# Node work every two gather slots in place of three, and dense units over 62 slots in place of 56

## Chip, cores and metric

The kernel runs on one core of one Trainium2 chip. The metric is the device time of one execution in microseconds (us). Before the change it is 1921.27 us, the median of three runs (1915.48 to 1932.33 us).

## What is computed

Two graph networks on one graph of 6250 nodes (128 features each) and 100000 edges, which are sorted by `dst`, with a layer norm after each. Cut to what matters:

```python
# layer 0: a message per edge, summed per target node
ef  = (relu(edge_attr @ We1 + be1) @ We2 + be2) * sigmoid(ts * Wt + bt)
msg = relu(concat([x[src], ef]) @ Wn1 + bn1) @ Wn2 + bn2
x   = layernorm(x + segment_sum(msg, dst) + x)
# layer 1: two rounds of mean aggregation
inv_deg = 1 / max(deg, 1)
y = relu((segment_sum(x[src], dst) * inv_deg) @ Wr0 + br0 + x @ Wo0)
z =      (segment_sum(y[src], dst) * inv_deg) @ Wr1 + br1 + y @ Wo1
out = layernorm(x + z)
```

## The kernel before, in words

The edges are cut into 196 groups of 512. The kernel has three phases: phase 0 is layer 0, and phases 1 and 2 are the two aggregation rounds of layer 1. The change is in phases 1 and 2 alone.

The rows `x[src]` lie in a table in HBM. GpSimd (POOL) fetches them with indirect DMAs (L653, into `rows`), four per group, 128 rows each: 784 in phase 0. In phases 1 and 2 only the last 76 groups are fetched so, which makes 304 gathers per phase. The first 120 groups have targets and sources so spread that it is cheaper to treat them as small dense matrices. Their sums are made in 72 **dense units** per phase: VectorE (DVE) writes 0/1 masks `OS` and `OD` (L1502, L1508), TensorE (PE) turns them into a piece of the adjacency matrix (`make_tiles`, L1258), ScalarE (ACT) copies it to `abuf` (L902), and PE multiplies it with the features, split into three bf16 parts, `x` and `x3l` in the rows (`use_tiles`, L1273). After every 12 units DVE adds the sums to `acc_a` (L1877).

The order is written by hand as 76 **slots** `l` per phase, and each engine runs its own part of each slot in order. In slot `l`:

- POOL fetches group `l` into one of four buffers; it waits for the sums of slot `l-4` (`seg_done`).
- PE sums group `l` with its one-hot matrices (`segment_sum`, L1067; in the rows `onehot` and `dst_abs` are the four buffers of those), then runs the slot's dense units, then the slot's node work. A sum may only begin when DVE has added the one before (`acc_done`), since there is one PSUM bank for it.
- DVE first adds the sums of slot `l-1` to `acc_a` (`fast_add`, L1459), then writes the slot's masks, then does the slot's node work.
- SyncE (SP) loads the one-hot matrices four slots ahead (L499), and node rows in and out (L477, L481, L412), all in one queue.

The **node work** turns sums into the next table, in seven chunks of 896 nodes. Chunks 0 to 5 are placed by `chunk_at`: chunk `c` begins at slot `HOOKS + 3c`, that is at 57, 60, ... 72, and its steps follow a fixed number of slots (the lag) behind. Chunk 6 comes after the last group, in two halves. The steps, with engine and lag:

- DVE, lag -1, phase 1 only: `inverse_degree` (L1675, L1677). DVE, lag 0: means (L1763, into `fm`).
- PE, lag 0: `turn_own` (transposes, L931). ACT, lag 1: `turned_out`, the copy into `fm` (L803). PE, lag 1: `node_chunk` (63 matmuls, L1187 to L1189).
- Phase 1: ACT, lag 2: `relu_out` (L812) and the first bf16 part (L777); DVE, lag 3: the rest (L1649); ACT, lag 3: the second part (L780); DVE, lag 4: the third part `x3l` (L1653). The parts are needed by the dense units of phase 2.
- Phase 2: DVE, lag 2: `add_residual` with its statistics (L1775, L1623); DVE and ACT, lags 3 and 4: moments, deviations and `norm_scale` (L1631, L752, L1608 to L1615, L759).
- SP: the store of the chunk (L412).

When all of a table is stored, SP releases POOL to the next phase (`tables`, L582 in phase 1). Four units of a phase run ahead of its slot 0, and `units_of` spreads the other 68 evenly over slots 0 to `IN_SLOTS - 1`, with `IN_SLOTS = HOOKS - 1`; the last use of tiles and the last dense sums come in the two slots behind.

Of the kernel before, what the change touches and what calls it, by code (L numbers as in the profile page):

```python
# [13 lines left out]
def gnn_program(nc, x, src, dst, edge_attr, edge_time, We1, be1, We2, be2, Wt, bt, Wn1, bn1, Wn2, bn2,  # L14
# [16 lines left out]
    U = 4  # L31
# [3 lines left out]
    NCH = NT // CT  # L35
# [19 lines left out]
    NS = NG - ND  # L55
# [17 lines left out]


    EARLY = 4
    HOOKS = NS - 3 * NCH + 2
    IN_SLOTS = HOOKS - 1
    PARTS = 3
    CA, CC = 7, 8
# [5 lines left out]
    with ctx:  # L85
# [39 lines left out]
        due, late = sb("due", [P, HALVES]), sb("late", [P, HALVES])  # L125
# [241 lines left out]

        def chunk_at(l, lag):

            c, r = divmod(l - HOOKS - lag, 3)  # L370
            return c if r == 0 and 0 <= c < NCH - 1 else None

        def oh_uses(ph, l):
# [15 lines left out]
        def _(sp):  # L389
# [136 lines left out]
            def sorted_order():  # L526

                def superblock(b, c):
                    for h in range(SBL):
                        if h == SBL - 1 and c is not None:  # L530
                            store(0, c, 0)
                        if c is not None:
                            keep_onehot(FIRST_SB + SBL * b + (h - 2 * U), h % U)
                        edges(FIRST_SB + SBL * b + h, h % U, FIRST_SB // U + BR * b + h // U)
                for k in range(U, FIRST_SB):
                    edges(k, k % U, k // U)
                superblock(0, None)
                with sp.Fori(1, NSB - (NCH - 2)) as b:
                    superblock(b, None)
                with sp.Fori(0, NCH - 2) as c:  # L540
                    superblock(c + (NSB - (NCH - 2)), c)
                for h in range(2 * U):
                    g = NG - 2 * U + h
                    keep_onehot(g - 2 * U, g % U)
                    edges(g, g % U, g // U)
                for g in range(NG - 2 * U, NG):
                    keep_onehot(g, g % U)
                    if g == NG - 2 * U + 5:
                        store(0, NCH - 2, 0)
                for l in range(U):  # L550
                    load_onehot(1, l)
                for t in BOTH:
                    store_last(0, t)
                sp.wait_ge(stored[1][0], 16 * (NCH - 1))
                sp.wait_ge(stored[1][1], 16 * 2)
                sp.sem_inc(tables, 1)
                for ph in (1, 2):
                    late = 2 * (ph == 2)
                    for l in range(NS):
                        if l >= U:  # L560
                            load_onehot(ph, l)
                        if l in (HOOKS - 8, HOOKS - 4):
                            load_chunk(ph, (l - (HOOKS - 8)) // 4)
                        c = chunk_at(l, U)
                        if c is not None and c + 2 < NCH:
                            load_chunk(ph, c + 2)
                        c = chunk_at(l, U + 2 + late)
                        if c is not None:
                            store(ph, c, c % 2)
                    for c in range(NCH - 1):  # L570
                        if HOOKS + 3 * c + U >= NS and c + 2 < NCH:
                            load_chunk(ph, c + 2)
                        if HOOKS + 3 * c + U + 2 + late >= NS:
                            store(ph, c, c % 2)
                    if ph == 1:
                        for l in range(U):
                            load_onehot(2, l)
                    for t in BOTH:
                        store_last(ph, t)
                    sp.wait_ge(stored[ph + 1][0], 16 * (NCH // 2 + 2 + (ph == 2)))  # L580
                    sp.wait_ge(stored[ph + 1][1], 16 * (NCH // 2))
                    sp.sem_inc(tables, 1)  # L582
# [104 lines left out]
        def _(act):  # L687
# [158 lines left out]

            def finish_nodes(ph):

                for l in range(NS, HOOKS + 3 * NCH + 5):
                    node_slot(ph, l)  # L850
                if ph == 1:
                    for t in BOTH:
                        relu_out(NCH - 1 + t, 0, (t,))
                else:
                    act.wait_ge(stored[3][0], 16 * (NCH // 2))
                    last_chunk(2)
# [445 lines left out]
        def _(dve):  # L1302
# [509 lines left out]
            def finish_nodes(ph):  # L1812

                fast_add(ph, NS - 1)
                dve.wait_ge(s["acc_done"], done_before(ph, False) + NS)
                chunk_means(ph, NCH, (1,))
                for l in range(NS, HOOKS + 3 * NCH + 5):
                    node_slot(ph, l)
                if ph == 2:
                    add_residual(NCH - 1, (0,))  # L1820
                    moments(2, NCH - 1, 0, (0,))
                    add_residual(NCH, (1,))
                    norm_scale(2, NCH - 1, 0, True, (0,))
                    moments(2, NCH, 0, (1,))
                    norm_scale(2, NCH, 0, True, (1,))
# [114 lines left out]
```

## Time and profile before

| | before |
|---|---|
| median of three runs | 1921.27 us |
| time of the profiled execution | 1916.52 us |
| its span | 1914.7 us |
| granted TensorE clock, mean | 0.965 |
| PE busy, share of the span | 88% |
| TensorE weight loads (PEld) | 69% |
| DVE | 74% |
| ACT | 48% |
| POOL | 74% |

Phase 0 ends with POOL's last gather at 1048 us, phase 1 runs to 1486 us, phase 2 to the end. The busy shares are means over the whole span; what a stage waits for is read from the rows of that stage. A row of the timeline gives start, duration, engine, line, operation, and in brackets how long the engine was idle before it and what released it. Of such rows "issue" means idle time for which the profile shows no cause.

### The profile page before, as it was taken

To read this page: it belongs to the slowest core of one execution; us is meant where nothing else is said; L and a number is where in the kernel's file an instruction comes from. 1 tells how busy PE (TensorE), PEld (TensorE's weight loads), DVE (VectorE), ACT (ScalarE), POOL (GpSimd) and SP (SyncE) were. 2 spreads that over 40 slices of the span, in tenths; PEclk is the share of its full clock that TensorE was granted. 3 is DMA by queue.
4 is the path that set the end of the run, shared out by engine and by line. 5 is a ranking of instruction groups with operands and counts; after the bars stand their busy time and mean duration, and the time that the engine had idled before them with its cause. 6 is when DMAs were issued, how large, how long until landed. Compare 5 with 4: busy or idle time off the path is not lost.

```text
span 1914.7 us, 39525 instructions
## 1 busy us (share of the span) xinstructions
PE 1681.4 (88%) x11743; PEld 1330.0 (69%) x11743; DVE 1417.5 (74%) x4307; ACT 910.0 (48%) x1576; POOL 1413.9 (74%) x1425
## 2 busy tenths in 40 slices
PE   5799999999899998999999799999867899999865
PEld 5587777777777777787778476666567566666665
DVE  6867777777777778887886876888766876888543
ACT  1465555555555556666667454444322444443211
POOL 5677777777777777777776677777776677777773
PEclk8899999999999999999999899999988999999887
DMA  6454444444444456656666333333454233334363
GB/s 164 140 147 132 130 129 131 126 134 126 126 133 132 128 172 186 184 176 184 190 186 187 88 104 101 96 99 103 118 154 133 87 106 99 92 100 132 103 196 118
DMA packets 187829, 257.27 MB, mean 134 GB/s; under 512 B 33981, under 2 KB 110738, under 8 KB 187674
## 3 DMA queue, kind: packets, MB, share of 16 engines
q1 hardware_dynamic: 143130, 164.14, 28.9%
q0 software_dynamic: 44544, 91.32, 17.0%
q8 instruction: 66, 1.08, 0.2%
q14 instruction: 89, 0.73, 0.1%
HBM read 222.57 MB, written 32.76 MB: 133 GB/s over the span
## 4 chain that ended last, share of the span: by engine, by line
POOL 55%; issue 19%; PE 13%; DVE 7%; DMA 3%; DVEq 1%; ACT 0%; SPq 0%; POOLq 0%
POOL rows L653 55%; PE bank L1273 3%; PE bank L1067 2%; DMA rows<-table,src_idx 2%; PE bank L1258 1%; PE bank L1100 1%; PE bank L1107 1%; PE bank L1113 1%; PE bank L1022 1%; DVE rank L1485 1%; DVEq L1451 1%; DVE prep L1338 1%; DVE efT L1596 1%; PE bank L1187 0%; DVE onehot L1440 0%
## 5 line engine op out<-in xcount | busy, mean ns | idle before, releaser
L653 POOL DMA_INDIRECT rows<-table,src_idx x1392 | 1388.7, 998 | 463.6 <-issue 417.6
L902 ACT CAST abuf<-bank 128x444 bf16<-128x444 f32 (+3 forms) x588 | 268.8, 544 | 352.2 <-PE bank L1258 352.2
L1273 PE MATMUL bank<-abuf,x 128*128 128x444 bf16 (+3 forms) x1176 | 321.2, 355 | 0.0
L732 ACT ACTIVATE msg<-msg 128x512 f32<-128x512 f32 x196 | 123.7, 631 | 394.5 <-DVE msg L1589 394.0
L1508 DVE TENSOR_SCALAR OD<-iota_w,perm_dst 128x112 f16<-128x112 f16 (+14 forms) x1470 | 278.1, 282 | 0.0
L1113 PEld LDWEIGHTS bank<-wn,efT 128*128 128x128 f32 x1568 | 205.9, 192 | 94.1 <-issue 93.6
L1589 DVE TENSOR_TENSOR msg<-bank,rows 128x512 f32<-128x512 f32 x196 | 134.5, 686 | 183.2 <-PE bank L1113 100.0
L739 ACT ACTIVATE tw<-tsb,cols 128x512 f32<-128x512 f32 x196 | 258.6, 1320 | 0.1
L1502 DVE TENSOR_TENSOR OS<-iota,perm_lo 128x1024 f16<-128x1024 f16 x216 | 189.2, 917 | 68.8 <-PE bank L1258 68.7
L1107 PE MATMUL bank<-h,we 128*128 128x512 f32 x392 | 203.8, 602 | 32.8 <-DVE efT L1596 31.9
L1459 DVE TENSOR_TENSOR sums<-sums,bank 128x256 f32 (+1 forms) x348 | 123.1, 354 | 127.0 <-PE bank L1067 104.4
L1273 PE MATMUL bank<-abuf,x3l 128*128 128x444 bf16 (+3 forms) x588 | 208.2, 354 | 0.0
L1113 PE MATMUL bank<-wn,efT 128*128 128x128 f32 x1568 | 206.7, 275 | 0.3 <-DVE efT L1596 0.3
L1100 PE MATMUL bank<-eaT,we 128*128 128x256 f32 x784 | 204.3, 384 | 0.0
L1273 PEld LDWEIGHTS bank<-abuf,x 128*128 128x128 bf16 x1176 | 113.4, 99 | 85.8 <-issue 4.1
L1258 PE MATMUL bank<-OD,OS 128*128 128x112 f16 (+14 forms) x1470 | 153.5, 252 | 20.3 <-DVE OD L1508 16.1
L1258 PEld LDWEIGHTS bank<-OD,OS 128*128 128x128 f16 x1470 | 139.6, 145 | 27.8 <-DVE OD L1508 17.2
L1596 DVE SCALAR_TENSOR_TENSOR efT<-bank,cols,tw 128x512 f32<-128x512 f32 x196 | 145.3, 741 | 2.0 <-PE bank L1107 2.0
L1100 PEld LDWEIGHTS bank<-eaT,we 128*128 128x128 f32 x784 | 135.2, 192 | 10.7 <-issue 0.2
L1067 PE MATMUL bank<-dst_abs,rows 128*128 128x128 f32 x608 | 88.5, 291 | 61.6 <-DMA rows<-table,src_idx 53.1
L727 ACT ACTIVATE h<-bank,cols 128x512 f32<-128x512 f32 x196 | 135.5, 691 | 11.9 <-PE bank L1100 11.3
L1067 PEld LDWEIGHTS bank<-dst_abs,rows 128*128 128x128 f32 x608 | 80.0, 200 | 77.9 <-DMA rows<-table,src_idx 68.5
(175 smaller groups left out, 2457.5 us busy)
## 6 DMA issues: line engine op xcount, KB each, us to landing
tsb<-in_edge_weight SPq DMA_DIRECT2D x196, 256.0 KB, 3.6
ea<-in_edge_attr SPq DMA_DIRECT2D x196, 128.0 KB
rows<-table,src_idx POOLq DMA_INDIRECT x1392
onehot<-kept_onehots SPq DMA_DIRECT2D x76, 256.0 KB
dst_abs<-kept_onehots SPq DMA_DIRECT2D x76, 256.0 KB, 3.0
kept_onehots<-onehot SPq DMA_DIRECT2D x38, 256.0 KB
kept_onehots<-dst_abs SPq DMA_DIRECT2D x38, 256.0 KB
table<-done_rows SPq DMA_DIRECT2D x19, 448.0 KB, 3.9
```

Of the source, the lines that this page charges most:

```text
L653: nc.gpsimd.indirect_dma_start(rows[:, u, j, :], None, table[ph][:, :], bass.IndirectOffsetOnAxis(ap=src_idx[:, g * TPG + j:g * TPG + j + ...
L739: nc.scalar.activation(tw[:, v % 2, :].rearrange("f (j p) -> f j p", j=TPG), tsb[:, v, :].rearrange("f (p j) -> f j p", j=TPG), ACT.Sigmoi ...
L902: last = nc.scalar.copy(abuf[:, n % 2, k, 0:WIDTH[p]], tile_banks[k][:, 0:WIDTH[p]])
L1067: last = nc.tensor.matmul(ps_s[:, 0:WN], data[:, j, :], oh[:, j, :], start=(j == 0), stop=(j == TPG - 1))
L1100: last = nc.tensor.matmul(to[:, :, odd, :], we1[:, odd, :], eaT[:, (u - 1) % 2, :].rearrange("c (q p) -> c q p", p=P), start=True, stop=True)
L1107: nc.tensor.matmul(ps_e[:, :], we2[:, :], h1[:, (u - 2) % 2, :], start=True, stop=True).then_inc(s["m2_done"], 1)
L1113: last = nc.tensor.matmul(ps_z[:, j * P:(j + 1) * P], efT[:, (u - 3) % 2, j * P:(j + 1) * P], wn1[:, 1, :], start=True, stop=True)
L1258: last = nc.tensor.matmul(tile_banks[k][:, of], OS[:, n % 2, :, a * count + k], OD[:, n % 2, k, of], start=True, stop=True)
L1273: last = nc.tensor.matmul(B[6 + p % 2][:, 0:WIDTH[p]], x3[:, t, part, :] if part < 2 else x3l[:, t, :], abuf[:, n % 2, k, 0:WIDTH[p]], sta ...
L1502: nc.vector.tensor_tensor(OS[:, n % 2, :, keys].rearrange("p s (b k) -> p s b k", b=many), iota10[:, 1:P + 1, keys].rearrange("p s (b k) - ...
L1508: last = nc.vector.tensor_scalar(OD[:, n % 2, k, FIRST_COL[p][a]:FIRST_COL[p][a] + W[b]], iota_w[:, 0:W[b]], perm_dst[:, at:at + 1], None, ...
L1596: nc.vector.scalar_tensor_tensor(out=efT[:, u % 2, :], in0=ps_e[:, :], scalar=be2_c, in1=tw[:, u % 2, :], op0=ALU.add, op1=ALU.mult).then_ ...
```

## The change

`GAP = 2` replaces the 3 in all places that speak of the distance between chunks. `HOOKS` was 76 - 3*7 + 2 = 57 and is 76 - 2*7 + 1 = 63. So chunks 0 to 5 begin at slots 63, 65, ... 73 in place of 57, 60, ... 72. `IN_SLOTS` is 62 in place of 56: 68 units over 62 slots (1.10 each) in place of 56 (1.21). No instruction is added or removed; lags, buffers and waits are what they were.

```diff
     EARLY = 4
-    HOOKS = NS - 3 * NCH + 2
+    GAP = 2
+    HOOKS = NS - GAP * NCH + 1
     IN_SLOTS = HOOKS - 1
...
         def chunk_at(l, lag):
-            c, r = divmod(l - HOOKS - lag, 3)
+            c, r = divmod(l - HOOKS - lag, GAP)
             return c if r == 0 and 0 <= c < NCH - 1 else None
...
                     for c in range(NCH - 1):
-                        if HOOKS + 3 * c + U >= NS and c + 2 < NCH:
+                        if HOOKS + GAP * c + U >= NS and c + 2 < NCH:
                             load_chunk(ph, c + 2)
-                        if HOOKS + 3 * c + U + 2 + late >= NS:
+                        if HOOKS + GAP * c + U + 2 + late >= NS:
                             store(ph, c, c % 2)
...
-                for l in range(NS, HOOKS + 3 * NCH + 5):
+                for l in range(NS, HOOKS + GAP * NCH + 5):
                     node_slot(ph, l)
```

The order of the instructions moves with it. (Lines of the kernel after are one higher.) First place: ACT at the end of phase 1, from the copy of chunk 5's transposes (`fm`) to the last `relu_out` (`done_rows`) of the first half of chunk 6. Before:

```order
L803 COPY fm<-bank 128x512
L803 COPY fm<-bank 128x384
L812 ACTIVATE done_rows<-bank 128x512
L812 ACTIVATE done_rows<-bank 128x384
L777 CAST x_50<-done_rows 128x7x128
L803 COPY fm<-bank 128x512
L803 COPY fm<-bank 128x384
L780 CAST x_50<-nm 128x7x128
L812 ACTIVATE done_rows<-bank 128x512
```

The first two rows are chunk 5's copy (slot 73), the next three chunk 5's relu and first part (slot 74), then come chunk 6's copy (slot 75), chunk 5's second part and chunk 6's relu. After:

```order
L804 COPY fm<-bank 128x512
L804 COPY fm<-bank 128x384
L813 ACTIVATE done_rows<-bank 128x512
L813 ACTIVATE done_rows<-bank 128x384
L778 CAST x_50<-done_rows 128x7x128
L781 CAST x_50<-nm 128x7x128
L813 ACTIVATE done_rows<-bank 128x512
```

Here the first two rows are chunk 6's copy. Chunk 5's relu and both its parts have moved behind it, and chunk 6's relu behind them.

Second place: DVE in phase 2, from one add of sums (`sums`) to the one two slots later, with the node work of chunk 4 and 5. Before:

```order
L1459 TENSOR_TENSOR sums<-sums,bank 128x128
L1775 TENSOR_TENSOR nm<-bank,xr 128x512
L1775 TENSOR_TENSOR nm<-bank,xr 128x384
L1623 BN_STATS stats<-nm 128x6 x7
...
L1459 TENSOR_TENSOR sums<-sums,bank 128x128
```

After:

```order
L1460 TENSOR_TENSOR sums<-sums,bank 128x128
L1764 TENSOR_TENSOR fm<-sums 128x896
L1776 TENSOR_TENSOR nm<-bank,xr 128x512
L1776 TENSOR_TENSOR nm<-bank,xr 128x384
L1624 BN_STATS stats<-nm 128x6 x7
L1609 RECIPROCAL rstd<-std 128x7
L1611 SCALAR_TENSOR_TENSOR shift<-mv,rstd 128x7
L1616 TENSOR_SCALAR done_rows<-nm,mv,rstd 128x128 x4
...
L1460 TENSOR_TENSOR sums<-sums,bank 128x128
```

The means of the next chunk and the `norm_scale` of the chunk before now stand in the same slot as `add_residual`; before, they had slots of their own.

Third place: SP at the end of phase 1, from the last load of node rows (`xo`) to the stores of chunk 6. Before:

```order
L477 DMA xo<-table 128x7x128
L499 DMA dst_abs<-kept_onehots 128x512 x2
L412 DMA table<-done_rows 128x7x128 x2
L499 DMA onehot<-kept_onehots 128x512 x2
L499 DMA dst_abs<-kept_onehots 128x512 x2
L507 DMA table<-done_rows 128x4x128
```

After:

```order
L478 DMA xo<-table 128x7x128
L413 DMA table<-done_rows 128x7x128 x3
L500 DMA onehot<-kept_onehots 128x512 x2
L500 DMA dst_abs<-kept_onehots 128x512 x2
L508 DMA table<-done_rows 128x4x128
```

Three chunk stores (3 to 5) now stand there in place of two (4 and 5), still ahead of the four one-hot loads for phase 2.

## Rows read from the trace of the kernel before

**Rows 1.** Page: busy time of the engines, and the costliest group (busy, mean ns)
```profile
PE 1681.4 (88%) x11743; PEld 1330.0 (69%) x11743; DVE 1417.5 (74%) x4307; ACT 910.0 (48%) x1576; POOL 1413.9 (74%) x1425
...
L653 POOL DMA_INDIRECT rows<-table,src_idx x1392 | 1388.7, 998 | 463.6 <-issue 417.6
```

**Rows 2.** Waits of POOL's gathers: us in total, times, longest us
```profile
POOL rows L653 <- issue: 417.6, 1370, 0.3
...
POOL rows L653 <- PE bank L1067: 4.0, 13, 0.3
```

**Rows 3.** Windows: POOL's gathers in phases 1, 2 and their node slots (stretch, length, busy, number)
```profile
1063.00:1476.20 413.20, 320.21 (x304) 0.94 0.38 108
1488.00:1892.00 404.00, 310.94 (x304) 0.95 0.40 119
1380.00:1476.20 96.20, 74.44 (x71) 0.82 0.49 139
1800.00:1892.00 92.00, 69.73 (x73) 0.85 0.57 173
```

**Rows 4.** Timeline, POOL: last gather of phase 1 and first of phase 2
```profile
1475.13 0.95 POOL L653 DMA_INDIRECT rows<-table,src_idx  x1 [0.31 <-issue]
1488.49 0.95 POOL L653 DMA_INDIRECT rows<-table,src_idx  x1 [12.41 <-SPq L582]
```

**Rows 5.** Timeline of a chunk in phase 1, DVE; last row is POOL's gather beside it
```profile
1405.84 0.29 DVE L1459 TENSOR_TENSOR sums<-sums,bank 128x128 f32 x1 [5.88 <-PE bank L1067]
...
1406.70 5.75 DVE L1677 RECIPROCAL sums<-sums 128x896 f32<-128x896 f32 x1
...
1413.84 1.08 DVE L1649 TENSOR_TENSOR nm<-done_rows,x 128x896 f32<-128x896 f32 x1
...
1415.92 1.09 DVE L1653 TENSOR_TENSOR x3l<-nm,x 128x896 bf16<-128x896 f32 x1 [0.81 <-ACT x L780]
...
1416.04 1.79 POOL L653 DMA_INDIRECT rows<-table,src_idx  x1 [0.30 <-issue]
```

**Rows 6.** Timeline of the end of phase 1: PE's last sums, then ACT
```profile
1468.01 1.16 PE L1067 MATMUL bank<-onehot,rows 128*128 128x128 f32 x8 [2.33 <-DMA rows<-table,src_idx]
...
1475.32 1.06 PE L1067 MATMUL bank<-dst_abs,rows 128*128 128x128 f32 x8
1477.60 1.16 PE L1067 MATMUL bank<-dst_abs,rows 128*128 128x128 f32 x8 [1.22 <-DMA rows<-table,src_idx]
...
1475.52 0.98 ACT L812 ACTIVATE done_rows<-bank 128x512 f32<-128x512 f32 x2 [8.04 <-PE bank L1189]
...
1479.56 0.97 ACT L803 COPY fm<-bank 128x512 f32<-128x512 f32 x2 [2.09 <-PE bank L931]
...
1483.58 0.60 ACT L812 ACTIVATE done_rows<-bank 128x512 f32<-128x512 f32 x1 [2.21 <-PE bank L1189]
```

**Rows 7.** Timeline of the last slots of phase 2: PE's sums, then DVE
```profile
1871.97 2.07 PE L1067 MATMUL bank<-dst_abs,rows 128*128 128x128 f32 x8 [6.22 <-DMA rows<-table,src_idx]
...
1879.37 1.06 PE L1067 MATMUL bank<-dst_abs,rows 128*128 128x128 f32 x8
...
1885.86 1.08 PE L1067 MATMUL bank<-onehot,rows 128*128 128x128 f32 x8
...
1891.89 1.06 PE L1067 MATMUL bank<-dst_abs,rows 128*128 128x128 f32 x8
1895.06 1.13 PE L1067 MATMUL bank<-dst_abs,rows 128*128 128x128 f32 x8 [2.12 <-DVE sums L1459]
...
1885.24 1.11 DVE L1615 TENSOR_SCALAR done_rows<-nm,mv,rstd 128x128 f32<-128x128 f32 x4
...
1894.65 0.27 DVE L1459 TENSOR_TENSOR sums<-sums,bank 128x128 f32 x1
```

**Rows 8.** Page: size and landing time of a chunk's store
```profile
table<-done_rows SPq DMA_DIRECT2D x19, 448.0 KB, 3.9
```

**Rows 9.** Windows, all engines, in phase 1's node slots (PE, PEld, DVE, ACT, POOL busy)
```profile
1420.00:1470.00 50.00, 34.99 (x234) 33.80 (x235) 31.39 (x26) 11.16 (x18) 38.53 (x38) 0.81 0.48 137
```

More of the change, by code:

```diff
@@ L1816, in finish_nodes @@
                 chunk_means(ph, NCH, (1,))
-                for l in range(NS, HOOKS + 3 * NCH + 5):
+                for l in range(NS, HOOKS + GAP * NCH + 5):
                     node_slot(ph, l)
```

## The prediction

> **What bounds the kernel now.** I read four views in this order. First the busy shares: PE 88%, POOL and DVE 74% each [rows 1]. By these alone the kernel looks like PE's. Then the waits, and there the reader should look at POOL. Its gathers have 1370 idle times that nothing explains, none longer than 0.3 us, and 13 that a sum on PE ended, again none longer than 0.3 [rows 2]. So a gather is followed by 0.3 us of issue time whatever PE does, and POOL never once waits for a free buffer. A gather is 998 ns busy on average [rows 1]; with 0.3 that is 1.30 us, and 1392 of them make 1806 us of a span of 1914.7. POOL is the bound though its share is 74%, because its issue time is not counted as busy.
>
> Third, the windows. Phase 1's 304 gathers take 413 us and phase 2's 404 [rows 3], without a gap. What remains of phases 1 and 2 is the stretch between the last gather of phase 1 and the first of phase 2, 12.41 us [rows 4], and the end after phase 2's last gather, some 23 us (1914.7 less 1892). Those, and the length of a gather, are all that a change in PE's, DVE's or ACT's order can move, as long as POOL does not begin to wait.
>
> Fourth, the timelines of these places [rows 5 to 7].
>
> **The change part by part.** Nothing is added or removed, so the terms are moves.
>
> (1) Dense units, 1.21 to 1.10 per slot. PE gets more room in slots 0 to 55. Nobody waits for it there [rows 2], so this is worth 0. The cover is POOL's stream itself; if PE lagged four slots, each us of lag would cost one.
>
> (2) Node work in phase 1 at two slots per chunk. A slot of gathers is 4 x (1.048 + 0.30) = 5.4 us here (74.44 us for 71 [rows 3]), so two slots are 10.8. DVE's work for a chunk is the longest. From an add at 1405.84 over the inverse, the next add, the means and the rest (1413.84 + 1.08) are 9.1 us, and `x3l` is 1.09 [rows 5], 10.2 in all. That is all of a chunk's work with two adds, and the third add goes with its slot. The wait of 0.81 ahead of `x3l` [rows 5] goes too, since the copy that it needs now comes behind the `rest` of the slot before, with an add and the means between. 10.2 stands against 10.8. It fits, narrowly: 0, and at worst 0.8 more per chunk (if the wait stays), 5 us over six chunks.
>
> (3) The length of a gather. A gather that begins inside one of DVE's two-input operations ends late: at 1416.04 one takes 1.79 us beside `x3l`, which runs until 1417.01 [rows 5]. An undisturbed one takes 0.95 [rows 4]. The excess is 304 x 0.945 = 287 us off 320.2 and 310.9 [rows 3], that is 33 and 24 us. It hangs on where such operations fall, not on how many stand in a slot. The masks of the units keep their number. Of the ten `rest` and `x3l` operations that run beside gathers in phase 1, two now come after the last gather (chunk 4's). An operation of 1.08 us hits most starts of a 1.25 us raster and costs half its length on average, about 0.5 each: -1 us. Bounds: -5 (no node operation of phase 1 hits any more; node slots have 74.44 - 71 x 0.945 = 7 us of excess [rows 3]) to +4 (each of the eight that are left hits for nearly its whole length).
> The Trainium skill, page "SBUF — State Buffer", section "Who interferes with whom", says that a VectorE instruction with two SBUF inputs contends with a GpSimd one that reads SBUF, but infers that it does not hold up the writing of DMA descriptors. By that inference this term would be 0 and the sum 1 us higher. The row at 1416.04 speaks against it for these gathers.
>
> (4) The end of phase 1. Chunk 5 now begins at slot 73, its `node_chunk` stands in slot 74, its `relu_out` in 75, its second and third parts behind the last sums. Before, the sums of slot 74 waited for that `node_chunk` (1475.32), and those of slot 75 started 1.5 us after the last gather's issue (1475.13 + 0.95 = 1476.08, then 1477.60) [rows 4, 6]. After, slot 74's gathers are issued 5.0 us before that, by 1471.1, so its sums begin at 1472.6 and end 1.1 later. Then the 63 matmuls of chunk 5 take 4.7 to 6.2 us: 4.7 from 1885.86 + 1.1 + 0.2 to 1891.89 [rows 7], 6.2 from 1468.01 + 1.16 to 1475.32 [rows 6], where part of them ran at the lower clock. The last sums begin at 1478.4 to 1479.9, 0.8 to 2.3 late. On ACT, chunk 6's copy (0.97 us at 1479.56 [rows 6]) is now followed by chunk 5's relu (0.98), and chunk 6's matmuls wait for that relu, because it empties their banks: 1.0 late. Behind it, ACT writes the first part (about as long as the copy), waits for the rest on DVE (1.08 [rows 5]), writes the second part (as long again) and only then runs chunk 6's relu: 3.0 us and three hand-overs, against 3.0 us that chunk 6's first half takes on PE from about 1480.6 to 1483.58 [rows 6]: 0 to 0.5. SP is held by chunk 5's store until that relu ends, about 7.5 us later than before, and issues four one-hot loads before chunk 6's stores. A chunk's store lands in 3.9 us [rows 8], and the last store is issued some 5.5 us after chunk 5's: 0 to 1. In sum 1.8 to 4.8, and I take 3.5. The start of phase 2 moves with it; DVE's first masks come some 6 us later, against 3.5 for POOL, which leaves no wait that I can find.
>
> (5) Phase 2. Here a gather takes 0.955 in the node slots (69.73 for 73), so two slots are 8 x 1.255 = 10.0 us. The chain from one chunk to the next now runs over PE and DVE in turn: sums and `node_chunk` 6.0 us (1885.86 to 1891.89), then residual and statistics until DVE adds at 1894.65, then the next sums at 1895.06 [rows 7]: 9.2 us. Before, that was spread over three slots. Now `norm_scale` of the chunk before also stands ahead of the add: 1.11 us at 1885.24 [rows 7] and two operations on seven columns ahead of it, which I put at 0.3, together 1.4. So a cycle is 10.6 us against 10.0 of supply. Where the clock was low it is longer: from 1871.97 to 1879.37 are 7.4 in place of 6.0, a cycle of 12.0. The clock is 0.85 over the node slots [rows 3], and the low pieces follow long idle times (6.22 us at 1871.97 [rows 7]), which get shorter; so I take one cycle in four as low, 11.0. The first cycle is still set by gathers; four follow until slot 74: 4 x (11.0 - 10.0) = 4 us behind. Slot 74's gathers are issued 5.0 us before the last at 1891.8, at 1886.8; with 1.5 to land its sums would begin at 1888.3, and so begin at 1892.3. `node_chunk` of chunk 5 follows, then the last sums at 1898 in place of 1895.06. What stands behind is as before. That is +3; bounds +1 (all fast, 1896.1) and +9 (all low). POOL does not wait for it: four buffers are 20 us.
>
> Sum: 0 + 0 - 1 + 3.5 + 3 = **+5.5 us**. The profiled execution is 1916.5 us, so 1922. The median of the runs shown is 4.8 higher, 1921.27, and with it the sum would be 1926.8. I start half way, at 1918.5, and forecast **1924**. A measurement of this kernel can tell about 1% (19 us) from no change.
>
> **Rivals.** *The chain in phase 2, and DVE in phase 1, fall behind for good* (slower). Place: the add in slot `HOOKS + 2c`, behind residual, statistics and `norm_scale`. With the low clock in every cycle, 12.0 to 12.6, and with DVE's wait of 0.8 kept in phase 1, the sum is 5 + 5 + 9 to 13 = 19 to 23: 1938 to 1942. It decides from a cycle of about 12.5 us. For it: the low clock of the node slots, 0.82 and 0.85 [rows 3]. Against: those low pieces stand behind idle times that shrink. Chance 0.12.
>
> *PE is the bound of the unit slots, as its 88% suggests* (faster). Then units moved to six slots in which PE idles would shorten the phase. Between 1420 and 1470 PE idles 15 of 50 us [rows 9]; over six slots of 5.4 us that is 10 us per phase, 1899 in all. Against it stands that POOL waits for no sum longer than 0.3 us [rows 2]. Chance 0.03.
>
> *Collisions on POOL thin out* (a little faster). Masks and gathers are in a raster; with fewer masks per slot they may hit less often. 50 us of excess are there, some 44 of them beside units. If a quarter of them went, that is -11, and with +5.5 about 1913. For it: the excess differs by 9 us between the phases with the same masks [rows 3]. Against: the number of operations is the same. Chance 0.15.
>
> *It does not do what it says*: the order shows the moves on all engines, so 0.
>
> **How the numbers follow.** The forecast has 0.70. Its own range is 1916 to 1936 (the bounds of terms 3 to 5 added up, -2 to +18, on 1918.5). The 8-in-10 range takes in most of the rival with collisions and the lower part of the slow one: 1909 to 1938. Faster by over 1% (below 1902): 0.03, the PE rival. Slower by over 1% (above 1940.5): 0.08, two thirds of the slow rival, whose upper end can lie higher where the clock falls further. Within 1%: 0.89.
>
> **What would show it.** Right: POOL's waits for sums still at 0.3 us; the phases' gathers at 413 and 404 us, give or take 5; the gap between phases 1 and 2 at 14 to 17 us in place of 12.4; the last sums of phase 2 later than 1.8 us after the last gather lands. Term 1 is wrong if POOL's waits vanish into a shorter stream with gathers of the same length. Term 4 is wrong if the gap is unchanged or over 18. Term 5 is wrong if the adds of phase 2's node slots come every 10 us. The whole is wrong if a PE or DVE wait of several us stands ahead of a gather in slots 63 to 75.

## The result, and the profile after

The change makes the kernel slower: 1944.2 us (median, 1941.5 to 1948.6) against 1924.2 us (1915.5 to 1932.3) for the kernel before on the same chip, a ratio of 1.0107 with a 95% interval of 1.0055 to 1.0158. That is +20 us where +5.5 were forecast, and above the range of 1909 to 1938. The profiled execution is 1948.6 us, its span 1946.9 us, the mean granted clock 0.969. (Lines are one higher than before.)

The page's busy shares and its costliest group, which answer [rows 1]:

```profile
PE 1691.4 (87%) x11743; PEld 1323.8 (68%) x11743; DVE 1420.1 (73%) x4307; ACT 909.6 (47%) x1576; POOL 1423.7 (73%) x1425
...
L654 POOL DMA_INDIRECT rows<-table,src_idx x1392 | 1398.5, 1005 | 470.8 <-issue 418.9
```

Every engine's share is a point lower over a span that is 32 us longer, with the same number of instructions. PE and POOL are 10 us longer busy each; the rest of the 32 us is waiting. The waits (us in total, times, longest us), against [rows 2]:

```profile
POOL rows L654 <- issue: 418.9, 1374, 0.3
POOL rows L654 <- SPq L583: 19.5, 1, 19.5
...
POOL rows L654 <- PE bank L1068: 2.6, 8, 0.4
...
DVE fm L1764 <- PE bank L1190: 45.2, 9, 6.2
...
PE bank L1068 <- DVE sums L1460: 25.3, 13, 4.4
```

In phases 1 and 2 POOL still has nothing but its 0.3 us of issue and no wait for a sum longer than 0.4. The lower two rows are a ring (two engines that wait for each other in turn): DVE's means wait for PE's chunk matmuls up to 6.2 us, and PE's sums wait for DVE's add up to 4.4 us. Neither gives POOL a wait, and both lie in the path that sets the end of phase 2.

The windows of phase 1's and 2's gathers (stretch, length, POOL busy, number; then clock, DMA share, GB/s), against the first two of [rows 3]:

```profile
1064.20:1477.95 413.75, 321.16 (x304) 0.97 0.39 108
1497.30:1908.15 410.85, 318.36 (x304) 0.96 0.39 110
```

Phase 1's stream is as long as before (413.2). Phase 2's is 7 us longer (404.0), all of it in the length of the gathers: 304 undisturbed ones would take 304 x 0.945 = 287.3 us, so the excess is 31 us where it was 24. The timeline of POOL between the phases, against [rows 4]:

```profile
1476.97 0.95 POOL L654 DMA_INDIRECT rows<-table,src_idx  x1 [0.30 <-issue]
1497.38 0.95 POOL L654 DMA_INDIRECT rows<-table,src_idx  x1 [19.47 <-SPq L583]
```

The gap is 19.5 us where it was 12.4. And the end behind phase 2's last gather, which ends at 1908.1, is 1946.9 - 1908.1 = 38.8 us where it was 22.9. Of the 32 us between the two profiled executions, 16 stand in the end, 7 in the gap, 7 in phase 2's gathers and 2 in phases 0 and 1. The experiments show that only the first of these is sure.

How the end comes about, on the timeline of PE in phase 2's node slots (against [rows 7]; two rows of a chunk's matmuls stand for its 21, and not all sums are shown):

```profile
1867.27 2.05 PE L1068 MATMUL bank<-dst_abs,rows 128*128 128x128 f32 x8 [2.43 <-DVE sums L1460]
...
1893.53 1.14 PE L1068 MATMUL bank<-dst_abs,rows 128*128 128x128 f32 x8 [4.32 <-DVE sums L1460]
...
1895.31 0.64 PE L1190 MATMUL bank<-wr,fm 128*128 128x128 f32 x2
...
1899.92 0.39 PE L1190 MATMUL bank<-wr,fm 128*128 128x128 f32 x2
...
1900.81 1.06 PE L1068 MATMUL bank<-dst_abs,rows 128*128 128x128 f32 x8
...
1906.88 2.04 PE L1068 MATMUL bank<-onehot,rows 128*128 128x128 f32 x8 [4.25 <-DVE sums L1460]
...
1920.96 1.26 PE L1068 MATMUL bank<-dst_abs,rows 128*128 128x128 f32 x8 [4.37 <-DVE sums L1460]
...
1928.25 1.06 PE L1068 MATMUL bank<-dst_abs,rows 128*128 128x128 f32 x8
```

and of DVE between the sums at 1900.81 and those at 1906.88:

```profile
1901.08 1.09 DVE L1764 TENSOR_TENSOR fm<-sums 128x896 f32<-128x896 f32 x1 [5.99 <-PE bank L1190]
1902.09 1.15 DVE L1776 TENSOR_TENSOR nm<-bank,xr 128x512 f32<-128x512 f32 x2
1903.27 1.45 DVE L1624 BATCH_NORM_STATS2 stats<-nm 128x6 f32<-128x128 f32 x7
...
1904.94 1.11 DVE L1616 TENSOR_SCALAR done_rows<-nm,mv,rstd 128x128 f32<-128x128 f32 x4
1906.45 0.29 DVE L1460 TENSOR_TENSOR sums<-sums,bank 128x128 f32 x1 [0.40 <-issue]
```

PE sums a slot (1893.53), runs a chunk, and stops; DVE has waited 6 us for just that chunk and now does the next chunk's means, this one's residual and statistics, and the `norm_scale` of the one before, in a row, before it adds; PE waits 4.3 us for the add. From sums to sums over two slots it is 1893.53 to 1906.88 = 13.35 us, and over slots 66 to 74 (1867.27 to 1920.96) 13.4 on average, while POOL delivers two slots in 10.35. The last sums begin at 1928.25, 20.1 us behind the last gather's issue; before, 3.3.

### The profile page after: what moved, and what is told of

It is laid out like the page before. It is cut to its first block, busy times and chain, and to the rows that moved or that the text cites. A ratio compares the mean times of both kernels' runs of the same rounds, so it can differ in the third digit from the quotient of the medians.

```text
span 1946.9 us, 39525 instructions
## 1 busy us (share of the span) xinstructions
PE 1691.4 (87%) x11743; PEld 1323.8 (68%) x11743; DVE 1420.1 (73%) x4307; ACT 909.6 (47%) x1576; POOL 1423.7 (73%) x1425
## 3 DMA queue, kind: packets, MB, share of 16 engines
q8 instruction: 66, 1.08, 0.2%
## 4 chain that ended last, share of the span: by engine, by line
POOL 54%; issue 19%; PE 14%; DVE 9%; DVEq 1%; DMA 1%; ACT 0%; SPq 0%; POOLq 0%
POOL rows L654 54%; PE bank L1274 3%; PE bank L1068 2%; DMA rows<-table,src_idx 1%; PE bank L1259 1%; PE bank L1101 1%; PE bank L1108 1%; PE bank L1114 1%; PE bank L1188 1%; PE bank L1189 1%; PE bank L1190 1%; DVEq L1452 1%; PE bank L1023 1%; DVE rank L1486 1%; DVE stats L1624 1%
## 5 line engine op out<-in xcount | busy, mean ns | idle before, releaser
L1259 PEld LDWEIGHTS bank<-OD,OS 128*128 128x128 f16 x1470 | 138.9, 145 | 24.9 <-DVE OD L1509 17.7
L1068 PE MATMUL bank<-onehot,rows 128*128 128x128 f32 x608 | 88.1, 289 | 63.7 <-DMA rows<-table,src_idx 51.2
L1101 PEld LDWEIGHTS bank<-eaT,we 128*128 128x128 f32 x784 | 135.1, 192 | 10.6 <-issue 0.2
L728 ACT ACTIVATE h<-bank,cols 128x512 f32<-128x512 f32 x196 | 135.1, 690 | 12.4 <-PE bank L1101 12.0
```

The lines of the kernel that those rows point to most:

```text
L1068: last = nc.tensor.matmul(ps_s[:, 0:WN], data[:, j, :], oh[:, j, :], start=(j == 0), stop=(j == TPG - 1))
L1101: last = nc.tensor.matmul(to[:, :, odd, :], we1[:, odd, :], eaT[:, (u - 1) % 2, :].rearrange("c (q p) -> c q p", p=P), start=True, stop=True)
L1259: last = nc.tensor.matmul(tile_banks[k][:, of], OS[:, n % 2, :, a * count + k], OD[:, n % 2, k, of], start=True, stop=True)
```

## The experiments

The times are medians, each against the kernel before on the same chip. Its median there was 1924.2 us for the kernel after, 1916.1 for the two runs of one phase, "means late" and "two slots, but early", 1920.0 for "before again", "means and scale late", "PE kept busy" and "before, masks in 4", and 1917.9 for the other three. Of each profile: phase 2's chunk cycle over slots 66 to 74, the start of the last sums behind the end of the last gather's issue ("late"), the end behind that gather, the gap between phases 1 and 2, and the streams of phases 1 and 2 added up.

| kernel | us | ratio (95%) | cycle | late | end | gap | streams |
|---|---|---|---|---|---|---|---|
| before | – | 1 | – | 3.3 | 22.9 | 12.4 | 815.9 |
| after | 1944.2 | 1.0107 (1.0055–1.0158) | 13.4 | 20.1 | 38.8 | 19.5 | 824.4 |
| phase 1 alone changed | 1917.8 | 1.0010 (0.9988–1.0032) | – | 3.0 | 19.4 | 19.1 | 818.1 |
| phase 2 alone changed | 1935.6 | 1.0095 (1.0064–1.0126) | 13.2 | 20.2 | 39.0 | 16.7 | 816.3 |
| means late | 1932.3 | 1.0081 (1.0055–1.0108) | 11.5 | 10.3 | 29.0 | 15.9 | 818.6 |
| two slots, but early | 1923.8 | 1.0037 (1.0016–1.0058) | – | 1.6 | 22.0 | 16.5 | 820.6 |
| before again | 1923.2 | 1.0014 (0.9997–1.0030) | – | 2.1 | 19.0 | 17.1 | 823.6 |
| means and scale late | 1923.9 | 1.0025 (1.0011–1.0038) | 10.3 | 5.6 | 23.7 | 18.2 | 820.9 |
| PE kept busy | 1931.4 | 1.0063 (1.0033–1.0093) | 11.7 | 8.1 | 26.7 | 16.6 | 821.3 |
| before, masks in 4 | 1899.2 | 0.9889 (0.9868–0.9911) | – | 3.4 | 22.9 | 12.5 | 796.8 |
| after, masks in 4 | 1909.2 | 0.9951 (0.9923–0.9978) | 13.3 | 19.1 | 37.7 | 17.4 | 792.7 |
| before, masks in 8 | 1942.3 | 1.0112 (1.0083–1.0141) | – | 4.6 | 21.6 | 17.8 | 843.0 |
| late steps, masks in 4 | 1893.1 | 0.9858 (0.9828–0.9888) | 10.05 | 3.1 | 21.4 | 17.3 | 792.3 |

Read the columns "late" and "end" together: the end is the lateness plus 16 to 20 us in every row. So for the end one question decides, how late the last sums are.

**Which phase.** The first two runs make the change in one phase each, in the kernel before; of the two tuples, which are read by phase, the second run has `(0, 3, 2), (0, 57, 63)`.

```diff
-    HOOKS = NS - 3 * NCH + 2
-    IN_SLOTS = HOOKS - 1
+    GAPS, HOOK = (0, 2, 3), (0, 63, 57)
```

> Phase 1 as in the kernel after (chunks at slots 63, 65, ... 73), phase 2 as before. Theory (the loss stands at the two ends, behind PE's and DVE's chain): the gap between POOL's last gather of phase 1 and the first of phase 2 is 17 to 20 us as after (12.4 before), the end behind the last gather 22 to 24 us as before; +7 us on the kernel before. Rival A (gathers got longer by chance hits of DVE's operations): the gap falls anywhere between 12 and 20 and the streams of 304 gathers differ by over 5 us from 413 and 403. Rival B (phase 2's end is late because phase 2 began late): the end is 30 us or more here too.

> Phase 1 as before, phase 2 as in the kernel after. Theory: gap 12 to 13.5 us, end behind the last gather 36 to 40 us as after (22.9 before); +14 to +16 us on the kernel before. Rival A: the end is as after but the time is off by over 6 us from that, because the gathers decide. Rival B: with phase 1 on time the end is below 30 us.

Phase 1 alone costs 1.7 us, within its interval of none; phase 2 alone costs 19.5. The two add up to the 20 of the whole, within the noise. As expected, the end is long with phase 2 (39.0 us) and not with phase 1 (19.4, below the 22 to 24 put); the times missed, as +7 was put for phase 1 and +14 to +16 for phase 2, and so did the second run's gap (12 to 13.5 put). PE in phase 2 of the second, and its window over slots 66 to 74 (length, PE busy, granted clock):

```profile
1893.89 1.20 PE L1067 MATMUL bank<-onehot,rows 128*128 128x128 f32 x8 [4.31 <-DVE sums L1459]
...
1907.29 2.05 PE L1067 MATMUL bank<-dst_abs,rows 128*128 128x128 f32 x8 [4.29 <-DVE sums L1459]
```

```profile
1854.48:1907.29 52.81, 36.28 (x261) 0.82 0.61 180
```

The ring is there as it is after the change: the same wait of 4.3 us ahead of the sums, the same cycle. The gap between the phases is 16.7 us here although phase 1 is that of before, and 19.1 in the first run:

```profile
1493.77 0.95 POOL L653 DMA_INDIRECT rows<-table,src_idx  x1 [19.12 <-SPq L582]
```

**What in the ring is long.** The next run takes phase 2's means out of the ring: they come one slot later on DVE, behind the next add.

```diff
-                c = chunk_at(l, 0)
+                c = chunk_at(l, int(ph == 2))
                 if c is not None:
...
                     chunk_means(ph, c)
```

> The kernel after, with the means of a chunk in phase 2 moved on DVE behind the next add of sums, in place of ahead of residual and statistics. Theory (the means wait for the matmuls of the chunk before, since they write the buffer that those read, so their 1.1 us stands in the chain): a cycle of two slots falls from 13.4 to 12.2 us, the end from 38.8 to 33 to 35 us, time 4 to 6 us under the kernel after. Rival C (the low clock of PE makes the cycle, not the length of DVE's part): the end stays at 37 to 39, or falls below 31 because PE's idle time in a cycle falls under the point at which the clock drops.

The cycle falls from 13.4 to 11.5 us, more than the 1.09 of the means, and the lateness to 10.3. The chunks themselves became shorter: four of the first six took 4.9 us, while after the change they took 5.6 to 6.7, and the granted clock over slots 66 to 74 is 0.96. So a shorter wait on PE also gave part of the clock back. The end of 29.0 us is shorter than the theory's 33 to 35 and lies where rival C had put it for a clock that comes back: both causes are at work. In time the ratio of 1.0081 can't be told from the 1.0107 of the whole change; the reading rests on the rows.

The clock is tried by itself. Twelve matmuls of the identity into a bank that nobody reads stand behind the transposes in each of phase 2's chunks; the order is else that of after.

```diff
                     turn_own(ph, c)
+                    if ph == 2:
+                        for _ in range(12):
+                            nc.tensor.matmul(B[3][:, 0:P], ident[:, :], ident[:, :], start=True, stop=True)
```

> The kernel after, with twelve more matmuls of the identity into an unused bank behind turn_own of each chunk in phase 2, where PE waits 4.3 us for DVE's add; nothing reads them. Theory (part of the 13.4 us cycle is the low clock after that wait: 6.3 to 6.7 in place of 4.9 us for a chunk's matmuls): chunks take 4.9 us, a cycle 11.5 to 12.2 us, the end 30 to 34 us. Rival E (the clock does not fall because of this wait): chunks stay at 6.2 to 6.7 and the end at 37 to 42.

The granted clock over PE's window of slots 66 to 74, after the change, and below it in this run:

```profile
1867.27:1920.96 53.69, 37.00 (x260) 0.84 0.59 175
```

```profile
1855.09:1901.79 46.70, 40.59 (x358) 1.00 0.69 202
```

All chunks take 4.9 to 5.0 us, and the cycle is 11.7. On PE and DVE of this run (lines three higher on DVE):

```profile
1878.56 1.13 PE L1068 MATMUL bank<-dst_abs,rows 128*128 128x128 f32 x8 [1.68 <-DVE sums L1463]
...
1884.48 1.09 DVE L1767 TENSOR_TENSOR fm<-sums 128x896 f32<-128x896 f32 x1 [4.37 <-PE bank L1190]
...
1889.85 0.29 DVE L1463 TENSOR_TENSOR sums<-sums,bank 128x128 f32 x1 [0.39 <-issue]
```

From sums to means 5.9 us of PE, from means to add 5.4 of DVE, and 0.4 to the next sums at 1890.28: 11.7. After the change PE's part was 1893.53 to 1901.08 = 7.55, DVE's 5.4. So the clock is worth 1.7 us in every cycle, and the ring stays longer than the 10.3 us in which POOL delivers even at full clock. The end is 12 us shorter than after, 26.7 us, below the 30 to 34 that were put. The median is still 11 us above before's, of which the end explains some 4 by the profiles; the rest stays open, and in time the run can't be told from after (1.0063 and 1.0107, with intervals that overlap).

Both the means and `norm_scale` out of the ring, each one slot later:

```diff
-                c = chunk_at(l, 0)
+                c = chunk_at(l, int(ph == 2))
...
-                    c = chunk_at(l, 4)
+                    c = chunk_at(l, 5)
                     if c is not None:
                         norm_scale(2, c, c % 2)
```

(the same 4 to 5 in ACT's part, and `add_residual` waits for the `norm_scale` of the chunk before, whose input it writes over).

> The kernel after, with the means and norm_scale (and ACT's norm) of phase 2 both moved behind the next add of sums. Theory (what stands between a chunk's matmuls and the next add sets the cycle): the chain is sums and matmuls 5.9 to 7.4, residual and statistics 2.6, add and hand-over 0.7, so 9.2 to 10.7 us against 10.0 of supply; end 23 to 27 us, time within 4 us of the kernel before with phase 1 at two slots per chunk (1917.8 in the last job). Rival C (the clock alone): the end stays over 30.

The cycle is 10.3 us, that is POOL's own, the last sums are 5.6 us late, and of the loss 0.25% is left. PE's longest waits are now for gathers and not for DVE, and the window's clock is 0.96:

```profile
1886.70 1.16 PE L1068 MATMUL bank<-dst_abs,rows 128*128 128x128 f32 x8 [1.69 <-DMA rows<-table,src_idx]
...
1892.03 1.66 PE L1068 MATMUL bank<-onehot,rows 128*128 128x128 f32 x8 [3.41 <-DMA rows<-table,src_idx]
```

```profile
1861.22:1902.52 41.30, 32.66 (x261) 0.96 0.71 213
```

**Is it the pitch or the place?** Two slots per chunk, but from slot 57 as before, so that six slots are left behind the last chunk:

```diff
-    HOOKS = NS - GAP * NCH + 1
+    HOOKS = 57
```

> Two slots per chunk in both phases, but chunks from slot 57 as before (57, 59, ... 67), and dense units over 56 slots as before. Theory (the pitch makes PE lag, which costs only if the last slots cannot win it back): PE falls some 15 us behind by slot 68 and wins it back in slots 69 to 75, which have no chunk; gap 11 to 13 us, end 20 to 23 us, time 1912 to 1926, not above the kernel before by more than 3 us. Rival D (the pitch itself costs, since POOL must wait for a buffer when PE lags): POOL waits over 5 us for sums, time as the kernel after.

The ring falls behind here too: 16.3 us late at slot 69. But the free slots win it back, the last sums are 1.6 us late, and the end is 22.0 us as put. What it costs instead is a little on POOL, which now waits for its buffers, in the waits:

```profile
POOL rows L654 <- PE bank L1068: 7.5, 15, 1.9
```

That is 3.5 us more than before [rows 2]. The time is 7.7 us above before's where at most 3 were put, so the pitch is not free here either: POOL's waits are about half of it, and the rest stays open (the gap came out at 16.5 us, not at 11 to 13). What the run shows is that the same slow chain makes no long end when six slots are left behind it.

**How far the same order varies.** The order of before, written in the kernel after:

```diff
-    GAP = 2
-    HOOKS = NS - GAP * NCH + 1
+    GAP = 3
+    HOOKS = 57
```

> The kernel before once more, for a second profile of it: how far its gap between phases 1 and 2 (12.4 us), its end (22.9 us) and the excess of its gathers (33 and 24 us) differ from one execution to the next. Theory (the end of phase 2 is what the change made longer): end 20 to 25 us, gap 12 to 17 us (e2, whose phase 1 is that of before, had 16.7), excess 20 to 33 us per phase. Rival A (chance hits of gathers make the difference): the end too moves by over 8 us.

The time is that of before within its interval. Yet the gap is 17.1 us where the first profile of the same order had 12.4, and phase 2's excess 30.4 where it had 23.6. So neither the +7 in the gap nor the +7 in phase 2's gathers of the profile after can be put down to the change. Over all profiles the gap is 12.4 to 17.8, mean 15.3, where phase 1 has its old order (five), and 15.9 to 19.5, mean 17.7, where its chunks begin at slot 63 (seven). The ends do not overlap: 19.0 to 22.9 us in the five profiles with phase 2 in its old order, 37.7 to 39.0 in the three with the changed one and nothing taken out of the ring.

**The gathers' excess.** In the profiles with whole masks 45 to 55 of the 57 to 65 us of excess lie on gathers that begin inside a mask `OS`, which compares two tensors. POOL and DVE after the change:

```profile
1326.70 1.46 POOL L654 DMA_INDIRECT rows<-table,src_idx  x1 [0.30 <-issue]
...
1326.45 1.58 DVE L1503 TENSOR_TENSOR OS<-iota,perm_lo 128x1024 f16<-128x1024 f16 x2 [0.58 <-PE bank L1259]
```

A long operation of DVE does not hold a gather by its length: in each reciprocal of 5.75 us, which has one input [rows 5], four or five gathers begin, and all 29 of the kernel before take 0.94 or 0.95 us, like this one at 1407.79:

```profile
1407.79 0.95 POOL L653 DMA_INDIRECT rows<-table,src_idx  x1 [0.30 <-issue]
```

So the mask was written in four operations of 32 rows each, in the order of before:

```diff
-                    nc.vector.tensor_tensor(OS[:, n % 2, :, keys].rearrange("p s (b k) -> p s b k", b=many),
-                                            iota10[:, 1:P + 1, keys].rearrange("p s (b k) -> p s b k", b=many),
-                                            blocks.unsqueeze(1).to_broadcast((P, P, many, count)), ALU.is_equal)
+                    SR = P // 4
+                    for s0 in range(0, P, SR):
+                        nc.vector.tensor_tensor(OS[:, n % 2, s0:s0 + SR, keys].rearrange("p s (b k) -> p s b k", b=many),
+                                                iota10[:, 1 + s0:1 + s0 + SR, keys].rearrange("p s (b k) -> p s b k", b=many),
+                                                blocks.unsqueeze(1).to_broadcast((P, SR, many, count)), ALU.is_equal)
```

> The kernel before (three slots per chunk), with each OS mask written by four operations of 32 rows in place of one of 128. In the kernel before 45 of the 56 us by which gathers of phases 1 and 2 are longer than 0.945 us stand beside those OS operations. Theory (a gather that begins inside such an operation waits for its end, and one may slip in between two): the excess falls to 15 to 25 us for both phases, time 25 to 38 us under the kernel before, below both kernels. Rival F (the operations follow each other so closely that no gather slips in): excess and time unchanged within 6 us. Rival G (the added operations make DVE late): POOL waits for sums, time up.

It is 21 us faster than before, where 25 to 38 were put. The windows of the gathers of both phases, and one gather inside eight pieces:

```profile
1066.35:1467.80 401.45, 307.70 (x304) 0.94 0.41 111
1480.30:1875.75 395.45, 303.01 (x304) 0.94 0.43 121
```

```profile
1327.28 1.08 POOL L654 DMA_INDIRECT rows<-table,src_idx  x1 [0.31 <-issue]
...
1326.86 1.99 DVE L1505 TENSOR_TENSOR OS<-iota,perm_lo 128x256 f16<-128x256 f16 x8
```

The gather is held only until the piece beside it ends, and takes 1.08 us. The excess of both phases is 36 us (15 to 25 were put), 22 of it on gathers that begin inside masks.

With masks in four the changed order was tried again, and with both late steps as well; the last of the three runs has the order of before and `P // 8`.

> The changed order, with each OS mask written in four operations of 32 rows, as in the run of the order before that had this edit. Theory (the loss is phase 2's chain over PE and DVE, whose cycle of some 13 us does not hang on POOL): gathers get shorter as they did there, so the chain is as late or later behind the last gather: lag of the last sums 20 to 23 us, end behind the last gather 38 to 42, and the kernel 15 to 25 us slower than the order before with the same edit (1899): 1914 to 1924. Rival (the loss comes from where gathers and masks fall in the changed order): with the masks cut the loss goes too, 1898 to 1904.

> The changed order with phase 2's means and norm_scale one slot later, as in the run that had both, and each OS mask in four operations. Theory: phase 2's cycle is 9.5 to 10.5 us as in that run, so nothing of the loss is left but the gap behind phase 1 (some 3 to 6 us): 1900 to 1906. Rival (with shorter gathers the supply in the node slots falls below the cycle, and the chain falls behind again): 1908 to 1918, with the last sums over 10 us behind their gather.

> The order before, with each OS mask written in eight operations of 16 rows. Theory (a gather is held until the end of the two-input operation beside which it begins): the excess beside OS, 45 to 50 us with whole masks and 21 with four pieces, goes to about 10, and the kernel to 1886 to 1892. Rival (the pieces' fixed cost on DVE, or gathers that meet more than one piece, eat the gain): 1895 to 1902, with an excess of 16 or more beside OS.

The changed order with masks in four keeps its cycle of 13.3 us, and its lateness of 19.1 and its end of 37.7 come close under what the theory gave; in time it is 1909, below the 1914 that I had put as the lower bound. By the profiles the end is 14.8 us longer than that of the old order with the same masks and the gap 4.9, but the streams are 4.1 shorter and phase 1 begins 6.4 earlier, in a part that the change does not touch. Against the order of before with the same masks its ratio is 0.9951 / 0.9889 = 1.006. With the steps out of the ring the loss is gone, the cycle is 10.05 us, and the time lies under the 1900 that was put: 1893 us, a ratio of 0.9858, which can't be told from the 0.9889 of the old order with masks in four, and is far below both kernels. Masks in eight fell outside both expectations: 1.1% slower than before. Two gathers and the masks beside them in that run:

```profile
1334.37 0.94 POOL L654 DMA_INDIRECT rows<-table,src_idx  x1 [0.30 <-issue]
1335.61 1.71 POOL L654 DMA_INDIRECT rows<-table,src_idx  x1 [0.30 <-issue]
...
1334.19 2.34 DVE L1505 TENSOR_TENSOR OS<-iota,perm_lo 128x128 f16<-128x128 f16 x16
```

Both begin inside sixteen pieces that end at 1336.53. The first is not held. The second ends 0.8 us behind the last piece, as the gather at 1416.04 ended 0.8 us behind the one long `x3l` [rows 5]: it was held through all the pieces that were left, as if they were one operation. Of the gathers that began inside a run of masks and more than 0.4 us ahead of its end, 10 of 127 took under 1.1 us with whole masks (the kernel after), 97 of 124 with four pieces, 79 of 153 with eight; the excess of all that began inside masks is 55, 22 and 66 us. With four pieces, too, 20 of the 28 that took over 1.1 us ended about 0.8 us behind the last piece. DVE is 84 us longer busy with eight pieces than before, but POOL waits for no sum longer than 0.3 us, so it is the length of the gathers that makes the streams longer. Why pieces of 16 rows often let no gather in while pieces of 32 mostly do was not tried and stays open.

## Why the prediction was wrong

**POOL as the bound, terms 1 and 2: right; term 3: too small to be seen.** POOL's issue waits are 0.3 us as before, so the spread of the dense units was worth nothing by POOL's waits. Phase 1's DVE work for a chunk:

```profile
1452.65 0.28 DVE L1460 TENSOR_TENSOR sums<-sums,bank 128x128 f32 x1
...
1459.17 1.03 DVE L1650 TENSOR_TENSOR nm<-done_rows,x 128x896 f32<-128x896 f32 x1
...
1460.31 1.08 DVE L1764 TENSOR_TENSOR fm<-sums 128x896 f32<-128x896 f32 x1
1461.31 1.08 DVE L1654 TENSOR_TENSOR x3l<-nm,x 128x896 bf16<-128x896 f32 x1
1462.31 0.28 DVE L1460 TENSOR_TENSOR sums<-sums,bank 128x128 f32 x1
```

1452.65 to 1462.31 is 9.7 us, where 10.2 was put, and the wait ahead of `x3l` is gone as argued. Term 3's -1 can't be seen: the streams of one and the same order differ by 8 us from profile to profile (815.9 and 823.6). For the same reason it says little that phase 2's stream of 410.9 us missed the 404 give or take 5. That the length of a gather hangs on DVE's two-input operations was right, and the masks in four show it by a run. Whoever takes the inference in the Trainium skill's page "SBUF — State Buffer", section "Who interferes with whom", that such operations do not hold up descriptor writing, to mean that they do not hold up a gather, is wrong here (1.79 us for 0.95 at 1416.04 [rows 5]). The section's rule, by which an operation with two SBUF inputs contends with a GpSimd instruction that reads SBUF, would cover them, as a gather reads `src_idx`; whether it is that read which waits, or the writing of descriptors, no run here shows.

**Term 4, the end of phase 1: not contradicted, but not shown.** +3.5 (1.8 to 4.8) was put, the means of five and seven profiles give +2.4 with gaps that overlap, and the change in phase 1 alone costs 1.7 us (-2.3 to 6.1); neither can be told from nothing. In the profile after it is +7, by more low clock than I had put and by a later landing of slot 74's gathers (its sums begin 2.6 us behind their issue where 1.5 was put). PE, then ACT, against [rows 6]:

```profile
1475.51 2.08 PE L1068 MATMUL bank<-dst_abs,rows 128*128 128x128 f32 x8 [3.42 <-DMA rows<-table,src_idx]
...
1484.04 1.06 PE L1068 MATMUL bank<-dst_abs,rows 128*128 128x128 f32 x8
...
1485.90 0.97 ACT L804 COPY fm<-bank 128x512 f32<-128x512 f32 x2 [5.40 <-PE bank L932]
1486.75 1.00 ACT L813 ACTIVATE done_rows<-bank 128x512 f32<-128x512 f32 x2
```

The last sums begin 6.1 us behind the last gather's issue where 2.3 to 3.8 were put, and the relu of chunk 5 stands between the copy and chunk 6's matmuls as the order said. The gap of 19.5 lies above the 18 at which I called this term wrong; the repeats say that a single profile could not decide it.

**Term 5, phase 2: this is the step that failed.** The mechanism was named (the chain over PE and DVE in turn, in term 5 and in the slow rival), and its size was wrong. I put a cycle of 11.0 us against a supply of 10.0, four times, from sums that start on time: slot 74's sums 5.5 us behind the end of their gathers' issue (1892.3 - 1886.8). They came 18.0 behind, at 1920.96, with the last gather of slot 74 issued by 1902.99. So the term's +3, with +9 as its upper bound, became an end that is 15.9 us longer. Three things were mis-sized:

- The cycle at full clock is 11.7 us, not 10.6. The chain left out the means (1.09 us), though the order shown ahead of the prediction has them between the add and the residual: `fm` has one buffer, so they can't start until PE has finished the chunk before, and they stand behind PE in the ring like the residual. It left out the 0.4 to 0.5 us of issue ahead of the add, too; PE's part and the residual with its statistics were 0.2 shorter each.
- The low clock falls in every cycle, not in one of four: +1.7 us each, where 0.35 (a quarter of 1.4) was put. I argued that the low pieces follow PE's idle times and that these shrink. They fell from 6.2 us [rows 7] only to 4.3, because the ring itself makes PE wait while DVE works; behind that wait a part of the matmuls ran at the lower level (1.2 GHz; a row of two takes 0.64 us, later 0.39), with the sums at 1906.88 from the first on (2.04 us for 1.06), with those at 1893.53 from the chunk on. Where PE had twelve more matmuls and idled at most 1.7 us, the clock was 1.00. Both together: 13.4 us.
- The ring did not start on time: slot 66 was 5.7 us late where 1.5 was put. Slot 64's sums already began 3.3 us behind their gathers' issue, with gathers as what they waited for (1.8 of the 4.2), and slot 64 to 66 took 1854.59 to 1867.27 = 12.7 us, a cycle that I had left to the gathers (the other 2.4).

The sum closes: 4.2 us late at slot 66, and 4 x ((13.42 - 11.0) - (10.35 - 10.0)) = 8.3 more, are the 12.5 that slot 74's sums were later than forecast.

(Two slips in the text ahead. A chunk is 42 matmuls in the trace, 14 of each of three lines, not 63; its duration was read from rows and does not hang on it. And half way between 1916.5 and 1921.27 is 1918.9, not 1918.5, which moves the forecast by 0.4 us.)

**The rivals.** The slow one, with 0.12, was the right one in its phase-2 half, and "decides from a cycle of about 12.5 us" was the right point; its phase-1 half did not happen. Its 1938 to 1942 is just below 1944. PE as the bound: no, nothing got faster. Collisions thinned out: no, but that their 50 us are there to be won was true, by another edit. Of the tests that I set down, "term 5 is wrong if the adds come every 10 us" asked only for the error on one side. The one for the whole, a wait of several us ahead of a gather, looked at POOL, which had no such wait; the loss stood behind the last gather.

## What to carry to other kernels

When node work or any second stream is packed closer, draw the ring: list every operation between one use of the shared engine and the next, and for each ask which single buffer ties it to the step before; an operation that was free with slack (the means here, 1 us) becomes part of the cycle. Price the ring at the clock that its own waits leave, not at the clock of a dense stretch, and leave slots behind the last chunk in which lateness can be won back (here that kept the end at 22.0 us, though the kernel was still 0.37% slower). And repeat the profile of the unchanged kernel before a difference of a few us at one place is called an effect.

## What the runs showed of the hardware

- An indirect gather on POOL that begins inside a DVE operation with two SBUF inputs is held until about its end: 1.46 and 1.79 us for 0.95 in the rows shown, while the 29 that began inside a one-input reciprocal of 5.75 us took 0.94 or 0.95. Cutting the mask in four made the whole kernel 1.1% faster (0.9889); cutting it in eight made it 1.1% slower (1.0112), as many gathers were then held through all the pieces that were left.
- A few us of waiting per cycle cost PE its clock again and again: 4.3 us of idle ahead of each chunk and a granted clock of 0.84, against 1.00 where twelve matmuls that nobody reads filled a part of it. In that run the end was 12 us shorter.
- The same instructions in the same order gave a gap between the phases of 12.4 to 17.1 us and streams 8 us apart, while the kernel's time moved by 0.14%.
